# Shared expert as the first step with two fp32r products, and down products of eight pairs split in three

**Profiler page.** The page is one execution under the profiler, slowest core; times in us unless marked ns, Lnnn a source line. Parts: engine busy times, 40 slices in busy tenths (PEclk is TensorE's granted clock), DMA queues, the critical chain, the costliest instruction groups (busy, mean ns, idle before and its releaser), DMA issues.

```text
span 591.0 us, 8143 instructions
## 1 busy us (share of the span) xinstructions
PE 574.6 (97%) x2382; PEld 388.1 (66%) x2382; DVE 381.4 (65%) x928; ACT 299.3 (51%) x608; POOL 247.1 (42%) x309
## 2 busy tenths in 40 slices
PE   6799999999999999999999999999999999999996
PEld 5667766677566775667756667667766667566763
DVE  3968575774857657666666756577485774855543
ACT  3673364734556353752638337382464734465332
POOL 2337413563154532635324551346414563163540
PEclk9899999999999999999999999999999999999999
DMA  7454415533156321663235432543415522165320
GB/s 270 182 187 143 151 47 186 161 118 132 46 200 190 125 84 55 211 194 125 73 120 175 142 125 72 183 143 114 158 37 188 207 97 87 54 223 195 109 72 18
DMA packets 28972, 79.80 MB, mean 135 GB/s; under 512 B 3265, under 2 KB 9601, under 8 KB 28673
## 3 DMA queue, kind: packets, MB, share of 16 engines
q1 hardware_dynamic: 28272, 79.05, 38.9%
q10 hardware_dynamic: 656, 0.24, 0.2%
HBM read 76.13 MB, written 3.15 MB: 134 GB/s over the span
## 4 chain that ended last, share of the span: by engine, by line
PE 87%; POOL 7%; issue 4%; ACT 1%; DVE 1%; DMA 1%; PEldq 0%; POOLq 0%; DVEq 0%
PE bank L1159 35%; PE bank L995 11%; PE bank L997 11%; PE bank L996 11%; PE bank L1101 5%; POOL spread_hi L483 4%; POOL spread_lo L483 3%; PE bank L1085 2%; PE bank L1105 2%; PE bank L1110 2%; PE bank L1069 1%; PE bank L1055 1%; PE bank L1077 1%; PE bank L1064 1%; PE bank L1056 1%
## 5 line engine op out<-in xcount | busy, mean ns | idle before, releaser
L1159 PE MATMUL bank<-prod,dn 128*128 128x512 f32 x528 | 256.4, 593 | 0.0
L935 DVE TENSOR_TENSOR prod<-bank,cwb 128x512 f32<-128x512 f32 x256 | 170.3, 682 | 104.5 <-ACT bank L671 82.7
L671 ACT ACTIVATE bank<-bank 128x512 f32<-128x512 f32 x256 | 142.6, 581 | 60.8 <-PE bank L997 60.3
L995 PE MATMUL bank<-xl,up_hi 128*128 128x512 f32 (+1 forms) x264 | 148.0, 561 | 0.3 <-DVE prod L935 0.3
L1159 PEld LDWEIGHTS bank<-prod,dn 128*128 128x128 f32 x528 | 98.0, 189 | 59.2 <-issue 45.1
L997 PE MATMUL bank<-xh,up_hi 128*128 128x512 f32 (+1 forms) x264 | 104.1, 394 | 0.0
L996 PE MATMUL bank<-xh,up_lo 128*128 128x512 f32 (+1 forms) x264 | 103.7, 393 | 0.0
L483 POOL TENSOR_TENSOR spread_hi<-upper,da_hi 128x512 fp32r<-128x512 f32 x32 | 39.6, 1239 | 119.4 <-DVE da_lo L792 94.7
L495 POOL TENSOR_TENSOR mix<-decay,smask 128x512 f32<-128x512 f32 x32 | 41.9, 1309 | 101.3 <-DVE smask L873 101.2
L995 PEld LDWEIGHTS bank<-xl,up_hi 128*128 128x128 f32 (+1 forms) x264 | 49.5, 188 | 33.6 <-issue 21.4
L996 PEld LDWEIGHTS bank<-xh,up_lo 128*128 128x128 f32 (+1 forms) x264 | 49.7, 188 | 24.2 <-issue 21.1
(11 more groups left out here) (129 smaller groups left out, 723.9 us busy)
## 6 DMA issues: line engine op xcount, KB each, us to landing
cwb<-cw_rows SPq DMA_DIRECT2D x128, 512.0 KB, 4.3
x_tok<-x SPq DMA_DIRECT2D x8, 256.0 KB, 2.9
dn<-w_down SPq DMA_DIRECT2D x2, 1024.0 KB, 12.2
x_res<-x_t SPq DMA_DIRECT2D x8, 256.0 KB, 2.7
out<-S SPq DMA_DIRECT2D x8, 256.0 KB, 4.3
landing<-w_up SPq DMA_DIRECT2D x3, 512.0 KB, 9.0
cw_rows<-cws SPq DMA_DIRECT2D x16, 64.0 KB, 2.1
prod<-w_up SPq DMA_DIRECT2D x1, 512.0 KB, 7.3
```

The lines of the kernel that those rows point to most:

```text
L671: act.activation(hid[:, :], hid[:, :], ACT.Silu).then_inc(u_read.sem, 1)
L935: dve.tensor_tensor(prod[:, p % DEPTH, :], bank[U_BANK[p % len(U_BANK)]][:, :], cwb[:, i % BLOCKS, p % 2, :], ALU.mult)\
L995: pe.matmul(out_, lhs_hi, rhs_lo, start=start, stop=False)
L1159: pe.matmul(bank[Y_BANK][:, :], dn[0:n, p, :], prod[0:n, p % DEPTH, :], start=(p == 0), stop=(p == NP)).then_inc(down_done.sem, 1)
```

**Old kernel.**

- time, median of 3: 595.92 us (593.07 to 596.68)
- profiled execution, own time: 593.77 us
- its span: 591.0 us
- granted TensorE clock, mean: 0.996
- busy: TensorE, VectorE, ScalarE, GpSimd: 574.6, 381.4, 299.3, 247.1 us
- down products (L1159), fp32, two recorded instructions each: 256.4 us busy, x528
- up products and other split ones (L995, L996, L997): 148.0, 104.1, 103.7 us busy in the up shapes, x264 each
- weighting on VectorE (L935), 128x512: 682 ns each, x256
- Silu on ScalarE (L671), 128x512: 581 ns each, x256

**Computes.**

```python
xn = layernorm(x)                                  # x: 8 batches, 512 tokens, 128 channels
s  = attn(xn)                                      # in-projection, causal conv, SSD scan, gated RMS norm, out-projection
shared = silu(xn @ Ws_up) @ Ws_down                # F = 64
w  = normalized sigmoid weights of the top 8 of 64 experts per token
h  = silu(einsum('td,edf->etf', xn, W_up))         # every expert on every token
y  = einsum('etf,efd->etd', h, W_down)
out = x + s * silu(shared + einsum('etd,te->td', y, w))
```

**Modification.** The shared expert becomes step 0: its up weights are put twice side by side, so all 128 rows of PSUM hold its hidden values twice. `shared` takes the fp32r high part (ScalarE copy) on rows 0 to 63 and the low part (VectorE subtraction) on rows 64 to 127, and two fp32r products with the high and the low part of the doubled down weights replace the fp32 product. The pairs are steps 1 to 32. For steps 11 to 18 ScalarE copies the weighted hidden values to `ph` (fp32r), VectorE subtracts to `pl`, and `mm3` replaces the fp32 down product; their down weights are split once, in batch 0. The spread tiles have four buffers and are made at the end of the step list of the batch ahead. Some slots of the fixed order move by one or two.

```diff
+LOW_BY_VECTOR = [11, 12, 13, 14, 15, 16, 17, 18]
+LOW_BY_POOL = []
+SPLIT = sorted(LOW_BY_VECTOR + LOW_BY_POOL)
...
-        spread_hi, spread_lo = sb("spread_hi", [P, 2, H, P], F32R), sb("spread_lo", [P, 2, H, P], F32R)
+        spread_hi, spread_lo = sb("spread_hi", [P, J, H, P], F32R), sb("spread_lo", [P, J, H, P], F32R)
...
+        ph, pl = sb("ph", [P, PARTS, T], F32R), sb("pl", [P, PARTS, T], F32R)
+        shared = sb("shared", [P, T], F32R)
...
-        DOWN_SLOT = [2, 3, 4, 4, 6, 7, 7, 9, 11, 12, 12, 13, 15, 16, 16, 18, 19, 20, 20, 20, 24, 24, 24, 25, 26,
-                     27, 30, 31, 31, 32, 33, 35, 35]
+        DOWN_SLOT = [2, 3, 4, 4, 5, 7, 7, 9, 11, 12, 12, 14, 15, 16, 17, 18, 19, 20, 21, 22, 24, 24, 24, 25, 26, 27,
+                      30, 31, 31, 32, 33, 35, 35]
-        WHEN = {"cum": [4], "taps": [2, 3, 3, 4, 4, 5], "xc": [5, 7], "spread": [0, 1, 3, 4], "decay": [6], "stats": [12],
+        WHEN = {"cum": [4], "taps": [2, 3, 3, 4, 4, 5], "xc": [5, 7], "spread": [32, 32, 33, 33], "decay": [6], "stats": [12],
...
+        def make_low(eng, b, p, done):
+            k = SPLIT.index(p)
+            high_ready.wait(eng, b, k)
+            after_parts_use(eng, b, k)
+            eng.tensor_tensor(pl[:, k % PARTS, :], prod[:, p % DEPTH, :], ph[:, k % PARTS, :].bitcast(F32),
+                              ALU.subtract).then_inc(done.sem, 1)
...
GpSimd, now at the end of enter(b), before in scan(b):
+                for j in range(J):
+                    yield WHEN["spread"][j]
+                    da_step.wait(pool, b)
+                    filled["between"].wait_previous(pool, b, j)
...
ScalarE:
+                if p == 0:
+                    u_read.wait(act, b, 0)
+                    down_done.wait_previous(act, b, 0)
+                    act.activation(shared[:, :], hid[:, :], ACT.Copy).then_inc(shared_high_ready.sem, 1)
+            def high(b, p):
+                k = SPLIT.index(p)
+                prod_ready.wait(act, b, p)
+                after_parts_use(act, b, k)
+                act.activation(ph[:, k % PARTS, :], prod[:, p % DEPTH, :], ACT.Copy).then_inc(high_ready.sem, 1)
...
                     if p:
                         activate(b, p)
+                    if p - 1 in SPLIT:
+                        high(b, p - 1)
...
VectorE:
+                if p == 0:
+                    shared_high_ready.wait(dve, b)
+                    dve.tensor_tensor(shared[F:2 * F, :], u_bank(b, 0)[F:2 * F, :], shared[F:2 * F, :].bitcast(F32),
+                                      ALU.subtract).then_inc(prod_ready.sem, 1)
+                    return
...
                     if p:
                         weigh(b, p)
+                    if p - 2 in LOW_BY_VECTOR:
+                        make_low(dve, b, p - 2, low_by_vector)
...
TensorE:
-                pe.matmul(bank[Y_BANK][:, :], dn[0:n, p, :], prod[0:n, p % DEPTH, :],
-                          start=(p == 0), stop=(p == NP)).then_inc(down_done.sem, 1)
+                if p == 0:
+                    pe.matmul(bank[Y_BANK][:, :], ws_lo[:, :], shared[:, :], start=True, stop=False)
+                    pe.matmul(bank[Y_BANK][:, :], ws_hi[:, :], shared[:, :], start=False, stop=False).then_inc(down_done.sem, 1)
+                    return
+                if p in SPLIT:
+                    k = SPLIT.index(p)
+                    wait_low(pe, b, p)
+                    mm3(bank[Y_BANK][:, :], dn_hi[:, k, :], dn_lo[:, k, :], ph[:, k % PARTS, :], pl[:, k % PARTS, :],
+                        start=False, stop=False).then_inc(down_done.sem, 1)
+                    return
+                k = WHOLE.index(p)
+                pe.matmul(bank[Y_BANK][:, :], dn[:, k, :], prod[:, p % DEPTH, :], start=False, stop=(p == NP))\
+                    .then_inc(down_done.sem, 1)
...
in the setup of batch 0 (TensorE):
+            into.advance(SLOT["cum"][0])
+            up(0, U_LEAD)
             into.advance(SLOT["between"][0])
```

More of the change, by code:

```diff
@@ L25 @@
 RING = 3
-DEPTH = 7
+DEPTH, PARTS = 7, 5
+LOW_BY_VECTOR = [11, 12, 13, 14, 15, 16, 17, 18]
+LOW_BY_POOL = []
+SPLIT = sorted(LOW_BY_VECTOR + LOW_BY_POOL)
 BLOCKS = 4
@@ L69, in build @@
     N = (w_proj.shape[1] - 2 * DI - H - E) // 3
-    F = ws_up.shape[1]
+    F = ws_up.shape[1] // 2
     NP = E // 2
@@ L91, in build @@
         up_hi, up_lo = sb("up_hi", [P, NP + 1, P], F32R), sb("up_lo", [P, NP + 1, P], F32R)
-        dn = sb("dn", [P, NP + 1, D])
+        NS = len(SPLIT)
+        WHOLE = [p for p in range(1, NP + 1) if p not in SPLIT]
+        NW = len(WHOLE)
+        dn = sb("dn", [P, NW, D])
+        dn_hi, dn_lo = sb("dn_hi", [P, NS, D], F32R), sb("dn_lo", [P, NS, D], F32R)
+        ws_land = sb("ws_land", [P, D])
+        ws_hi, ws_lo = sb("ws_hi", [P, D], F32R), sb("ws_lo", [P, D], F32R)
         wp_hi, wp_lo = sb("wp_hi", [P, w_proj.shape[1]], F32R), sb("wp_lo", [P, w_proj.shape[1]], F32R)
@@ L237, in build @@
         s_setup = sem("setup_made")
+        s_down_split = sem("split_down_weights_landed")
+        s_down_hi, s_down_lo = sem("down_high_parts_made"), sem("down_low_parts_made")
+        s_shared_hi, s_shared_lo = sem("shared_down_high_made"), sem("shared_down_low_made")
         s_passed = sem("lone_waits_passed")
@@ L274, in build @@
         u_filled, u_read = signal("up_in_psum", NQ), signal("hidden_ready", NQ)
-        prod_ready = signal("weighted_hidden_ready", NP)
+        prod_ready = signal("weighted_hidden_ready", NQ)
+        high_ready = signal("high_part_ready", NS)
+        low_by_vector = signal("low_part_by_vector_ready", len(LOW_BY_VECTOR))
+        low_by_pool = signal("low_part_by_pool_ready", max(1, len(LOW_BY_POOL)))
+        shared_high_ready = signal("shared_high_part_ready", 1)
         down_done = signal("down_product_done", NQ)
@@ L300, in build @@
         UP_HIGHS_LATER, UP_LOWS_LATER = [4, 6], [1, 6, 9]
+        DOWN_SPLIT_AT = [11, 12]
         WARM, KEEP_WARM = 9, {"transposes": 5, "routing": 18, "spread": 7}
@@ L335, in after_use, with wait_low, after_parts_use @@
         def after_use(eng, b, p):
-            if p >= DEPTH:
-                down_done.wait(eng, b, p - DEPTH)
-            else:
-                down_done.wait_previous(eng, b, max(q for q in range(NQ) if (q - p) % DEPTH == 0))
+            q = p - DEPTH if p >= DEPTH else max(q for q in range(1, NQ) if (q - p) % DEPTH == 0)
+            b = b if p >= DEPTH else b - 1
+            if q in SPLIT:
+                wait_low(eng, b, q)
+            else:
+                down_done.wait(eng, b, q)
+        def wait_low(eng, b, p):
+            if p in LOW_BY_POOL:
+                low_by_pool.wait(eng, b, LOW_BY_POOL.index(p))
+            else:
+                low_by_vector.wait(eng, b, LOW_BY_VECTOR.index(p))
+        def after_parts_use(eng, b, k):
+            if k >= PARTS:
+                down_done.wait(eng, b, SPLIT[k - PARTS])
+            else:
+                down_done.wait_previous(eng, b, SPLIT[max(m for m in range(NS) if (m - k) % PARTS == 0)])
+        def make_low(eng, b, p, done):
[4 more added lines that the diff above has]
+                              ALU.subtract).then_inc(done.sem, 1)
         def first(b):
@@ L353, in build, with u_bank @@
         QUARTER = NP // 4
-        land = [prod[:, 0:2, :].rearrange("p a t -> p (a t)"), landing[:, 0, :],
-                landing[:, 1, :], landing[:, 2, :]]
+        land = [prod[:, 0:2, :].rearrange("p a t -> p (a t)"), decay[:, 0:2, :, :].rearrange("p a h t -> p (a h t)"),
+                landing[:, 0, :], landing[:, 1, :]]
+        land_split = landing[:, :, :].rearrange("p a t -> p (a t)")[:, 0:NS * D]
         land_proj = mix[:, :, :, :].rearrange("p a h t -> p (a h t)")[:, 0:WP]
-        land_su = gate_t[:, 0:F]
+        land_su = gate_t[:, 0:2 * F]
+        def u_bank(b, p):
+            return bank[U_BANK[(b + p) % len(U_BANK)]]
         def up_quarter(q):
@@ L367, in build @@
         SPLITS = [up_quarter(q) for q in range(4)]
-        HALF = NP // 2
+        HALF = NW // 2
         def split_low(eng, n):
@@ L404, in spread_weights @@
                     if i >= BLOCKS:
-                        prod_ready.wait(sp, b, 2 * (i - BLOCKS) + 1)
+                        prod_ready.wait(sp, b, 2 * (i - BLOCKS) + 2)
                     else:
-                        prod_ready.wait_previous(sp, b, 2 * (i - BLOCKS) + 1 + NP)
+                        prod_ready.wait_previous(sp, b, 2 * (i - BLOCKS) + 2 + NP)
                     kept = cw_rows[bass.ds(b % 2, 1), :, :].rearrange("a (h q) t -> (a h) q t", h=2)
@@ L415, in window @@
                 spread_weights(b, range(BLOCKS, BLOCKS + 2))
+                if b == 0:
+                    sp.wait_ge(s_split_lo, 6)
+                    sp.dma_start(land_split, w_down[:, NW * D:NP * D]).then_inc(s_down_split, 16)
                 if done is not None:
@@ L430, in land_down @@
             def land_down(i):
-                sp.dma_start(dn[:, i * HALF:(i + 1) * HALF, :].rearrange("p a t -> p (a t)"),
```

(97 more changed lines are left out.)

18 lines of the change are left out of this document (8 added, 10 removed).

**Outcome.** Run time went down by 1.2%.

| | before | after |
|---|---|---|
| time, median | 595.01 us (593.07 to 596.68, 4 runs) | 586.70 us (586.42 to 588.69, 4 runs) |
| profiled execution, own time | 593.77 us | 586.67 us |
| its span | 591.0 us | 584.9 us |

The ratio is 0.9878, with a 95% interval of 0.9855 to 0.9902: faster by 1.2%, or 8.3 us. That is less than half of the 18 us of the sum; the time lies in the forecast range, near its upper end.

The account below looks back on a forecast made before the run. TensorE was taken to bound the kernel, so time follows the products it issues. About 18 us saved, less 0 to 3 us lost on feeding engines and about 1 us of setup, took 595.9 us to 579 us, range 574 to 588.

Parts of the forecast that it names:

- the 18 us of the sum: Predicted total saving from split pairs, shared expert, spread tiles and the moved up product, before losses on the feeding engines.
- A split pair saves 0.17 us, 11 us in all: Down products: three fp32r products (0.69 us) replace one fp32 product (0.87 us), eight pairs in eight batches.
- The shared expert goes from 0.87 to 0.46 us, 3.2 us in all: Shared expert's down product on TensorE: two fp32r products replace one fp32 product, saving 0.40 us in each of eight batches.
- TensorE's wait for the spread tiles vanishes in seven batches, 2.9 us: Of TensorE's 5.4 us wait for spread tiles, all but batch 0's 2.5 us should go, saving 2.9 us.
- One up product moved into the wait of batch 0 gives 0.7 us: In batch 0 spread tiles can't start earlier; an up product moved into TensorE's wait there gives about 0.7 us.
- The setup costs about 1 us more for splitting the weights: In the setup, splitting the down weights was to add about 1 us.
- VectorE, filled nearly to the brim, is mostly absorbed, 0 to 3 us lost in all: Five more us of VectorE work over some 17 nearly fill it; slack absorbs most, 0 to 3 us lost.
- The strongest way to a slower kernel: VectorE lags in steps 13 to 20, ScalarE stalls, TensorE waits 3 us a batch: about 602 us; slower by over 1%: 0.04.

**Why the prediction was right in its direction and wrong in its size.**

The prediction said faster, 579 us with a range of 574 to 588, from 595.9. Against its base of 595.9 the time of 586.7 us lies within the range, but the median before settled at 595.0 us and the gain was 8.3 us, half of the 17 that were forecast.

**Main cause.** The products saved about what was forecast, but two waits took back about 9 us. A late transfer in batch 0 cost 4.4 us: with the down weights landing early in a tile of their own, the kernel took 582.27 us instead of 586.70. One chain behind VectorE's extra work cost 0.79 us in each batch: with two down products put back ahead of the token projections the period fell from 69.12 to 68.33 us and the time to 583.38 us. With both together the kernel took 577.77 us, 8.9 us less than the change as made.

- *A split pair saves 0.17 us, 11 us in all.* Right for the products: three fp32r products step on by 0.71 us, where one fp32 product takes 0.87 us. With VectorE's low parts left out the period was 1.25 us shorter than the 69.32 us of the kernel without split pairs, close to 8 x 0.16 = 1.3. With the low parts and both repairs it was 0.98 us shorter; the other 0.26 us go with a stretch of 2.90 us, against 2.65 without the low parts, around the scan's products for the fourth quarter of the tokens.
- *The shared expert goes from 0.87 to 0.46 us, 3.2 us in all.* The new side was right, the old one too small. Its fp32 product of 64 rows took about 0.41 us more than that of a pair (2.36 us against 1.95 us for the same group), so the saving was about 0.8 us a batch, some 6 us in all. This error hid part of the others.
- *TensorE's wait for the spread tiles vanishes in seven batches, 2.9 us.* The wait went, the time came back only in part. TensorE then reached the up product that waits for ScalarE's exponentials and table load, about 0.46 us a batch. With the spread tiles put back the period grew by only 0.26 us, 1.8 us over seven batches; the median grew by 3.2 us, and the rest of that is open. By the distance between starts the old wait had cost 0.57 us a batch (320.88 to 321.68, against 0.23), so 0.46 us in its place leaves little.
- *One up product moved into the wait of batch 0 gives 0.7 us.* Not seen: without split pairs batch 0 took 78.69 us against 79.20, and that is less than the shared expert alone saves. TensorE's next wait in batch 0, for a product weighted behind ScalarE's exponentials and table load, was 1.14 us with the new order, with split pairs or without, and 0.28 us before it.
- *The setup costs about 1 us more for splitting the weights.* This term was mis-sized, and it is one of the two that failed. The work itself, a copy of 1.06 us on ScalarE and a subtraction of 1.23 us on VectorE, was small, and with an early landing batch 0 took 78.37 us, no longer than without any split. But the step counted only the work and not the transfer ahead of it: it could not be issued before the last up split, at 47.85 us, and it held ScalarE for 6.18 us. TensorE stood for 0.76 and 2.21 us, and then ran at a granted clock of 0.62 from 58 to 62 us. That one transfer made batch 0 4.8 us longer, where the step had counted about 1 us for the whole setup.
- *VectorE, filled nearly to the brim, is mostly absorbed, 0 to 3 us lost in all.* The picture was right: VectorE was busy 15.48 of 17 us and TensorE did not wait in that stretch. The size was wrong: with the low parts left out the period was 1.05 us shorter, about 7 us over seven batches. The step asked whether VectorE could keep up over the stretch and not which product came next behind it. A chain of mask, `mix`, `xw`, decayed state and state began about a microsecond late, and the same change had moved two down products from in front of the product that needs it to behind it.
- *The strongest way to a slower kernel was VectorE falling behind by 3 us a batch.* It went in that direction, but with a third of that size, and not as a general lag.

As made, the splitting of the eight pairs brought nothing: without it the kernel took 586.21 us, with it 586.70. What the change gained came from the shared expert, about 0.8 us a batch, and from the spread tiles and the new slots.

**What to carry to other kernels.**

When a change adds one-time work to a tuned pipeline, cost the transfer that feeds it and what the fixed order of each engine has behind its wait, not only the instructions. When an engine in the shadow gets more work, look past its busy share for the chains that run through it, and for what the bounding engine has queued in front of the product at the end of each. Compare one period and the first batch apart from each other: the total alone would have hidden that a steady gain of 1.4 us a batch was half eaten by a loss at the start. Read the old cost of what is replaced from its own rows: a product of the same width with half the rows was slower here, not equal.

**What the runs showed of the hardware that was not expected.**

After the idle 2.21 us in batch 0, TensorE's products of 512 columns stepped on by 0.43 us instead of 0.23 (58.56 to 58.98). Five did so, and the one before them by 0.60 instead of 0.34, about 1.3 us lost on top of the wait. The granted clock was 0.50 from 58 to 60 us, the lower of the two levels of 1.2 and 2.4 GHz; the 0.62 of 58 to 62 holds some of each. The Trainium skill, "TensorE: Matmul & The Clock Gate", section "What's actually happening", states that the clock falls to 1.2 GHz when the engine has been idle; the step of 0.43 us here agrees. The drop does not come at one fixed place: in the kernel with the two down products moved, TensorE waited the same 2.21 us (until 58.82), the next products still stepped on by 0.23 us, and the clock fell only at about 60.1 us: it was 1.00 from 58.8 to 60.2 and 0.50 from 60.2 to 63.6 us.

The idle time that the profile records for TensorE understates a stall: 0.56 us were shown where the product started 0.79 us late, 0.19 us where it was 0.46, and none where 0.25 us were lost at the fourth chunk. The distance between starts, compared with the same group elsewhere, gave the number that the experiment confirmed.

The shared expert's fp32 product of 64 rows, between products of 128 rows, held TensorE about 0.41 us longer than one of 128 rows (2.36 us against 1.95 us for the same group). The cause is open.

VectorE's convolution taps, with operands in SBUF, took 1022 ns in the mean before the change and 833 ns after, while the spread tiles that GpSimd had made beside them moved ahead. The Trainium skill, "SBUF — State Buffer", section "SBUF: two separate sides", states that a VectorE instruction with two SBUF inputs and a GpSimd instruction that reads SBUF exclude each other on a shared pair of ports; the traces agree: with the spread tiles alone put back among the taps of the same batch, these took 1085 ns in the mean, against 833 ns in the changed kernel.
